# A gram matrix of the tokens in the first attention, x loaded first, rounding of weights split, other fill counts

## What was changed

The product of values and keys is taken from one matrix. With Xn the normalised tokens, `gram` is Xn^T Xn, with one more column for the sums of the tokens; `key_rows` is gram times the key weights plus the bias terms, and the product of the value weights with it, plus a second product for the value bias, is what `p_fold` held before. Keys and values of single tokens are not made any more. The products are accumulated as soon as each tile is normalised; two of the first four tiles are normalised by ScalarE. The transposes stay, since y needs them, but stand beside the chain. Both halves of x are sent before the first pack of weights. ScalarE clears four of the eight key pads in its early waits, rounds the first half of the weights in this stage and the second half in the expert layer. The end of the stage doesn't wait for the later weights; the expert loop waits for them before its first down product. Some fill counts change.

```diff
-    FILL_RANK, FILL_TABLE, FILL_GROUP, FILL_WEIGHTS, FILL_X, FILL_SECOND, FILL_LOOP = (5, 5, 1, 2, 3, 2, 3) if T == TILES else (3, 5, 1, 2, 6, 1, 1)
+    FILL_RANK, FILL_TABLE, FILL_GROUP, FILL_WEIGHTS, FILL_X, FILL_SECOND, FILL_LOOP = (6, 7, 1, 3, 3, 2, 3) if T == TILES else (3, 5, 1, 2, 6, 1, 1)
-        FILL_MAX = 3
+        FILL_MAX = 2
```

```diff
+EARLY_PADS = 4
+ROUNDS, ROUNDED_FIRST = 4, 2
+def round_weights(nc, c, n):
+    at = slice(n * E // ROUNDS, (n + 1) * E // ROUNDS)
+    nc.scalar.activation(c.w_high[:, at], c.w_in[:, at], ACT.Copy).then_inc(c.w_rounded, 1)
+    def zero_keys_by_scalar(self, lo, hi, one, done):
+        for pad in (self.k_pad[0] + self.k_pad[1])[lo:hi]:
+            self.nc.scalar.activation(pad[:], one.broadcast_to([P, N]), ACT.Copy, scale=0.0).then_inc(done, 1)
...
         @block.sync
             sp.dma_start(c.x[:, 0:CT, :], io["x"][:, 0:CT, :]).then_inc(x_in[0], 16)
+            sp.dma_start(c.x[:, CT:, :], io["x"][:, CT:, :]).then_inc(x_in[1], 16)
             sp.dma_start(first_in.all[:], io["pack_first"]).then_inc(first_here, 16)
-            sp.dma_start(c.x[:, CT:, :], io["x"][:, CT:, :]).then_inc(x_in[1], 16)
...
-            sp.wait_ge(later_in, 16 * 3)
...
         @block.scalar
-            for u, (lo, hi) in enumerate(HALVES):
-                norm.root(act, range(lo, hi), u + 1)
+            padded.zero_keys_by_scalar(0, 2, warm[:, 0:1], zeroed)
+            norm.root(act, range(0, CT), 1)
+            act.wait_ge(inverted, 1)
+            for t in range(CT - BY_SCALAR, CT):
+                norm.apply_by_scalar(xn[:, t, 0:D], t).then_inc(xn_by_scalar, 1)
+            padded.zero_keys_by_scalar(2, 3, warm[:, 0:1], zeroed)
+            norm.root(act, range(CT, TILES), 2)
+            padded.zero_keys_by_scalar(3, EARLY_PADS, warm[:, 0:1], zeroed)
             for u, (lo, hi) in enumerate(HALVES):
                 act.wait_ge(xt_ready, u + 1)
                 nc.scalar.activation(xnt[:, lo * P:hi * P], p_t[u][:], ACT.Copy).then_inc(xnt_ready, 1)
-            act.wait_ge(vkwo_ready, 1)
-            nc.scalar.activation(vk_wo[:], p_fold[:, 1], ACT.Copy).then_inc(vkwo_copied, 1)
-            act.wait_ge(fold_ready, 1)
-            nc.scalar.activation(fold[:], p_fold[:, 2], ACT.Copy).then_inc(fold_copied, 1)
-            for n in range(W_CHUNKS):
-                at = w_chunk(n)
-                act.wait_ge(w_here[n], 16)
-                nc.scalar.activation(c.w_high[:, at], c.w_in[:, at], ACT.Copy).then_inc(w_high, 1)
+            act.wait_ge(product_ready, FOLD)
+            nc.scalar.activation(fold[:], p_fold[:, 2], ACT.Copy).then_inc(product_kept, 1)
+            act.wait_ge(c.w_here[0], 16)
+            for n in range(ROUNDED_FIRST):
+                round_weights(nc, c, n)
...
         @block.vector
-            for n in range(TILES):
-                dve.wait_ge(kv_ready, n + 1)
-                if n >= 4:
-                    dve.wait_ge(vk_ready, n - 3)
-                nc.vector.tensor_tensor(kv[n % 4][:], p_kv[n % 2][:, 0:2 * D], bkv, ALU.add).then_inc(kv_copied, 1)
+            own.wait(own.did(nc.vector.tensor_scalar(all_bk[:], bkv[:, 0:D], float(N // P), None, ALU.mult)))
+            dve.wait_ge(product_ready, GRAM)
+            nc.vector.tensor_copy(gram[:], p_gram[:, 0:D + 1]).then_inc(product_kept, 1)
+            dve.wait_ge(product_kept, GRAM_KEPT)
+            total = gram[:, D:D + 1]
+            nc.vector.scalar_tensor_tensor(out=bias_rows[:], in0=wkv[:, 0:D], scalar=total, in1=all_bk[:],
+                                           op0=ALU.mult, op1=ALU.add).then_inc(product_kept, 1)
+            dve.wait_ge(product_ready, KEYS)
+            nc.vector.scalar_tensor_tensor(out=key_rows[:], in0=bkv[:, 0:D], scalar=total, in1=p_keys[:, 0:D],
+                                           op0=ALU.mult, op1=ALU.add).then_inc(product_kept, 1)
             dve.wait_ge(fold_here, 16)
-            dve.wait_ge(vk_ready, TILES)
-            nc.vector.tensor_tensor(vk[:], p_fold[:, 0], mask, ALU.mult).then_inc(vk_masked, 1)
-            dve.wait_ge(fold_copied, 1)
+            dve.wait_ge(product_ready, VK)
+            nc.vector.tensor_tensor(vk[:], p_fold[:, 0], mask, ALU.mult).then_inc(product_kept, 1)
+            dve.wait_ge(product_ready, VKWO)
+            nc.vector.tensor_copy(vk_wo[:], p_fold[:, 1]).then_inc(product_kept, 1)
+            dve.wait_ge(product_kept, FOLD_KEPT)
...
         @block.tensor
+            def gram_of(t):
+                return nc.tensor.matmul(p_gram[:, 0:D + 1], xn[:, t, 0:D], xn[:, t, :], start=t == 0, stop=t == TILES - 1)
+            def turn(t):
+                return nc.tensor.transpose(p_t[t // CT][:, t % CT * P:(t % CT + 1) * P], xn[:, t, 0:D], c.ident)
             pe.wait_ge(warmed, 1)
             keep_warm(nc, p_y[0][:].rearrange("p t d -> p (t d)"), warm[:], WARM_FIRST)
+            for t in range(CT - BY_SCALAR):
+                pe.wait_ge(xn_ready, t + 1)
+                gram_of(t)
+            for t in range(CT - BY_SCALAR, CT):
+                pe.wait_ge(xn_by_scalar, t - (CT - BY_SCALAR) + 1)
+                gram_of(t)
             pe.wait_ge(first_here, 16)
+            for t in range(CT):
+                last = turn(t)
+            last.then_inc(xt_ready, 1)
             fill(nc, c, p_spare, FILL_FIRST)
-            for u, (lo, hi) in enumerate(HALVES):
-                if u:
-                    fill(nc, c, p_spare, 1)
-                pe.wait_ge(xn_ready, u + 1)
-                for t in range(lo, hi):
-                    last = nc.tensor.transpose(p_t[u][:, (t - lo) * P:(t - lo + 1) * P], xn[:, t, :], c.ident)
-                last.then_inc(xt_ready, 1)
-            for n in range(TILES):
-                pe.wait_ge(xnt_ready, n // CT + 1)
-                if n >= 2:
-                    pe.wait_ge(kv_copied, n - 1)
-                nc.tensor.matmul(p_kv[n % 2][:, 0:2 * D], xnt[:, n * P:(n + 1) * P], wkv,
-                                 start=True, stop=True).then_inc(kv_ready, 1)
-                if n >= 1:
-                    vk_of(n - 1)
-            vk_of(TILES - 1)
+            for t in range(CT, TILES):
+                pe.wait_ge(xn_ready, t - BY_SCALAR + 1)
+                last = gram_of(t)
+                if t == TILES - 2:
+                    turn(CT)
+            last.then_inc(product_ready, 1)
+            turn(CT + 1)
+            pe.wait_ge(product_kept, GRAM_KEPT)
+            nc.tensor.matmul(p_keys[:, 0:D], gram[:, 0:D], wkv[:, 0:D], start=True, stop=True).then_inc(product_ready, 1)
+            turn(CT + 2)
+            turn(CT + 3).then_inc(xt_ready, 1)
+            pe.wait_ge(product_kept, BIAS_ROWS)
+            nc.tensor.matmul(p_fold[:, 0], bkv[:, D:2 * D], bias_rows[:], start=True, stop=False)
+            pe.wait_ge(product_kept, KEYS_KEPT)
+            nc.tensor.matmul(p_fold[:, 0], wkv[:, D:2 * D], key_rows[:], start=False, stop=True).then_inc(product_ready, 1)
             fill(nc, c, p_spare, 1)
...
+            if first:
+                act.wait_ge(c.w_here[1], 16)
+                for n in range(ROUNDED_FIRST, ROUNDS):
+                    round_weights(nc, c, n)
...
             if first:
+                dve.wait_ge(c.w_rounded, ROUNDS)
                 split_weights(2)
...
+                    if first and done == 0:
+                        pe.wait_ge(c.later_in, 16 * 3)
```

More of the change, by code:

```diff
@@ L244, in zero @@
             self.nc.gpsimd.memset(hid[:, HID:], 0.0).then_inc(done, 1)
+    def zero_keys_by_scalar(self, lo, hi, one, done):
+        for pad in (self.k_pad[0] + self.k_pad[1])[lo:hi]:
+            self.nc.scalar.activation(pad[:], one.broadcast_to([P, N]), ACT.Copy, scale=0.0).then_inc(done, 1)
     def zero_by_scalar(self, done):
         one = self.c.ident[:, 0:1]
-        for pads in self.k_pad:
-            for pad in pads:
-                self.nc.scalar.activation(pad[:], one.broadcast_to([P, N]), ACT.Copy, scale=0.0).then_inc(done, 1)
+        self.zero_keys_by_scalar(EARLY_PADS, 2 * GH, one, done)
         for t in range(TILES):
@@ L266, in attention_a @@
         wq, wo, bq, bo, mask = (fold_in[n] for n in ("wq_a", "wo_a", "bq_a", "bo_a", "head_mask"))
-        xn = s.sb("xn", [P, TILES, D])
+        xn = s.sb("xn", [P, TILES, D + 1])
         xnt = s.sb("xnt", [P, N])
-        kv = [s.sb(f"kv{n}", [P, 2 * D]) for n in range(4)]
+        gram = s.sb("gram", [P, D + 1])
+        all_bk = s.sb("all_bk", [P, D])
+        bias_rows = s.sb("bias_rows", [P, D])
+        key_rows = s.sb("key_rows", [P, D])
         vk = s.sb("vk", [P, P])
@@ L276, in attention_a @@
         p_t = [s.psum(f"p_t{u}", [P, CHUNK]) for u in range(2)]
-        p_kv = [s.psum(f"p_kv{n}", [P, 512]) for n in range(2)]
+        p_gram = s.psum("p_gram", [P, 512])
+        p_keys = s.psum("p_keys", [P, 512])
         p_fold = s.psum("p_fold", [P, 4, D])
@@ L288, in attention_a @@
         xnt_ready = s.sem("xnt_ready")
[L289 to L296, removed]
+        xn_by_scalar = s.sem("xn_by_scalar")
```

(59 more changed lines are left out.)

## The program it belongs to

```python
qkv = (x @ w_qkv.T + b_qkv).reshape(b, n, 3, dh, h)
q, k, v = ...                                   # (b, h, n, dh), h = 8, dh = 16
attn = jnp.einsum('bhik,bhjk->bhij', q, k)
out = jnp.einsum('bhik,bhkj->bhij', attn, v)
return out.transpose(0, 2, 1, 3).reshape(b, n, d) @ w_o.T + b_o
```

## Where the time went without the edit

| | before |
|---|---|
| time, median of 3 | 320.93 us (320.28 to 321.93) |
| the profiled execution's own time | 318.6 us |
| its span, slowest core (core 1) | 316.8 us |
| spans of cores 0 to 7 | 314.0, 316.8, 313.1, 316.3, 315.7, 311.1, 314.8, 310.3 us |
| granted clock of cores 0 to 7 | 0.989, 0.984, 0.989, 0.994, 0.983, 0.999, 0.984, 1.0 |
| TensorE products busy | 299.1 us (94%) |
| VectorE busy | 211.4 us (67%) |
| ScalarE busy | 184.0 us (58%) |
| fills and warm-up of the helper on line 152 into `f_bank` | 120 instructions, 34.0 us |

### One profiled run, no edit

One profiled execution on the slowest core, in us unless ns is written; L12 is line 12 of the kernel. 1 busy time (PEld: TensorE's weight loads), 2 busy tenths in 40 slices (PEclk: granted clock), 3 DMA queues, 4 the chain that ended last, 5 costly groups with the idle time before them and its releaser, 6 DMA issues. The chain is left out here.

```text
span 316.8 us, 6158 instructions; the slowest of 8 cores (310.3 to 316.8 us)
## 1 busy us (share of the span) xinstructions
PE 299.1 (94%) x2042; PEld 230.9 (73%) x2042; DVE 211.4 (67%) x589; ACT 184.0 (58%) x370; POOL 55.4 (18%) x73
## 2 busy tenths in 40 slices
PE   8999799899999999988999999999999998899994
PEld 3766588899999977546666666676766566689993
DVE  3658975458676657598979787988881158245763
ACT  2147971666554525588477768676668731366651
POOL 0400033443321001036000103000000001544100
PEclk9999967999999999999999999999999999999999
DMA  7992001101000000003000300110000010111000
GB/s 191 305 326 91 1 8 35 33 28 33 19 25 20 2 0 0 0 2 69 0 2 2 66 2 0 37 33 2 3 0 2 1 35 0 41 35 34 19 2 33
DMA packets 4125, 12.17 MB, mean 38 GB/s; under 512 B 1056, under 2 KB 1696, under 8 KB 3840
## 3 DMA queue, kind: packets, MB, share of 16 engines
q1 hardware_dynamic: 2880, 9.30, 10.1%
q0 software_dynamic: 1216, 2.49, 2.8%
HBM read 9.16 MB, written 1.05 MB: 32 GB/s over the span
## 5 line engine op out<-in xcount | busy, mean ns | idle before, releaser
L1236 DVE TENSOR_REDUCE s_row_max<-s_bank 128x1 f32<-128x512 f32 x128 | 80.6, 684 | 14.4 <-PE s_bank L1366 14.3
L1175 ACT ACTIVATE s_prob<-s_bank 128x512 f32<-128x512 f32 x128 | 69.0, 608 | 30.9 <-PE s_bank L1396 30.2
L1396 PEld LDWEIGHTS s_bank<-s_q_st,k_pad 128*128 128x128 f32 x256 | 43.0, 189 | 17.3 <-ACT s_prob L1175 9.3
L1396 PE MATMUL s_bank<-s_q_st,k_pad 128*128 128x256 f32 x256 | 55.3, 305 | 0.2 <-ACT s_prob L1175 0.2
L1366 PE MATMUL s_bank<-k_pad,s_q_st 128*128 128x512 f32 x128 | 52.4, 422 | 1.9 <-DVE s_row_max L1236 1.5
L620 POOL DMA_INDIRECT f_x_slot<-x_rows,f_x_index x38 | 36.4, 959 | 86.0 <-DVE f_x_index L753 41.2
L878 PE MATMUL f_bank<-w_high,f_x_parts 128*128 x152 | 38.7, 338 | 0.0
L1409 PE MATMUL s_bank<-s_prob,v_all 128*32 128x256 f32 x512 | 34.3, 385 | 0.4 <-ACT s_prob L1175 0.4
L152 PE MATMUL f_bank<-pack_first 128*128 128x256 f32 x120 | 34.0, 420 | 0.4 <-issue 0.4
L905 PE MATMUL f_bank<-w_out,f_turned 128*128 x228 | 32.3, 278 | 1.8 <-DVE both L800 1.7
L658 ACT ACTIVATE f_turned<-f_bank 128x512 f32<-128x512 f32 (+2 forms) x44 | 23.7, 538 | 16.4 <-PE f_bank L894 16.0
(11 more groups left out here) (172 smaller groups left out, 399.2 us busy)
## 6 DMA issues: line engine op xcount, KB each, us to landing
w_in<-in_w_in SPq DMA_DIRECT2D x2, 1408.0 KB, 13.2
w_out<-in_w_out SPq DMA_DIRECT2D x2, 768.0 KB, 17.7
k_pad<-s_k_st SPq DMA_DIRECT2D x12, 128.0 KB, 2.4
pack_b<-in_pack_b SPq DMA_DIRECT2D x1, 777.0 KB, 19.6
f_x_slot<-x_rows,f_x_index POOLq DMA_INDIRECT x38
x<-in_x SPq DMA_DIRECT2D x2, 256.0 KB, 3.8
x_rows<-both SPq DMA_DIRECT2D x2, 256.0 KB, 2.0
pack_first<-in_pack_first SPq DMA_DIRECT2D x1, 320.0 KB, 3.2
```

The lines of the kernel that those rows point to most:

```text
L1175: nc.scalar.activation(prob[n % (2 * GH)][:].rearrange("p a q -> p (a q)"), e_bank(n)[:], ACT.Exp, scale=SCALE).then_inc(exp_done, 1)
L1236: nc.vector.reduce_max(row_max[u % 2][:, t, h, half:half + 1], p_s[n % RING][:], AX_X).then_inc(max_done, 1)
L1396: last = nc.tensor.matmul(e_bank(n)[:, a * UQ:(a + 1) * UQ], k_pad[g % 2][h][:, first:first + P], q_st[g][:, at:at + UQ], start=True, stop ...
```

## Measured

The edit saved 3.0% of the run time.

| | before | after |
|---|---|---|
| time, median | 320.61 us (319.28 to 321.93, 4 runs) | 310.79 us (310.40 to 311.28, 4 runs) |
| ratio | | 0.9695, 95% interval 0.9651 to 0.9738 |
| the profiled execution's own time | 318.6 us | 310.4 us |
| its span, slowest core | 316.8 us (core 1) | 308.6 us (core 4) |
| granted clock, lowest and highest core | 0.983, 1.0 | 0.999, 1.0 |

The kernel became faster by 9.8 us, against 5.5 us forecast. Run once more beside the kernel before, the changed kernel took 311.46 us against 318.13, a ratio of 0.9786 (0.9714 to 0.9858): the kernel before itself varies from 316.5 to 321.9 us, the changed one from 310.4 to 312.3.

The account below looks back on a forecast made before the run. TensorE and VectorE waiting for each other in the first attention was taken to hold up all later stages, with a lowered clock in the routing: 320.9 - 3.5 - 2.0 = 315.4 us, 8 times in 10 between 311.5 and 319.5.

Parts of the forecast that it names:

- The first term: First attention: the new chain ends the sum 3.0 us earlier and the reciprocal's 0.44 us wait goes; 3.5 us in sum.
- the clock: Routing, 34 to 40 us: new fills in TensorE's idle time may end the dip; some 4 us, half counted, 2 us.
- the chain of products: First attention: products straight from normalised tokens; matrix done near 13.1 us, sum near 15.2 instead of 18.24, 3.0 us earlier.
- The 0.44 us: First attention: rounding halves no longer stand before the next root, which held the reciprocal up by 0.44 us.
- loads of later weights: End of the first attention: these loads leave it; they were not what ended it, so no gain was counted.
- The rival: New chain leaves TensorE gaps; a second 6 us dip over routing and expert loop gives 323.4 us; slower given 0.06.

## Looking back

### Why the prediction was too cautious: two terms too small, one wait overlooked

**The main cause.** The first attention ends earlier, on a stage end that doesn't wait for the later loads, and the routing behind it keeps TensorE's full clock in the first profile. From slowest core to slowest core the expert layer starts 4.0 us earlier (28.10 to 24.12), and the way from there to its loop takes 22.27 us instead of 25.59. Over all cores the layer starts at 23.4 us in the mean instead of 29.0, and its routing takes 22.3 to 22.4 us on every core, where it took up to 26.0. The shorter chain needs the moved wait: with the wait for the later weights put back, the changed kernel took 317.14 us instead of 311.46. The fills, products whose result nobody reads, matter beside them: with the old counts put back it took 314.37 us.

**Where the missing 4.3 us lie.** The forecast gain of 5.5 us was 3.5 for the first attention and 2.0 for the clock; 9.8 was measured. The first term measured 4.0 and the second 3.3; 0.9 came behind the loop's start, for which nothing was counted. The remaining 1.6 us are no effect of the change that the profiles show: the kernel before took 320.61 us in its timed executions and 318.6 in the profiled one from which the terms were read. Beside the second run of the changed kernel it took 318.13, and the gain was 6.7 us.

**Right: the chain of products.** The prediction built the new chain from durations of the old one: TensorE free at about 8.9 us, the matrix done near 13.1, the sum at 15.2, 3.0 us earlier. On the changed kernel's slowest core the first gram started at 8.84 us, the matrix was ready to copy at 12.74, and the sum ended at 14.51, 3.7 us earlier. The 0.44 us for which VectorE's reciprocal waited for ScalarE, which before the change rounded all weights inside the first attention, went as forecast: the next reciprocal has no wait in the trace.

**Too small: 3.5 us for the first attention, read from one core.** That core, core 1, was the slowest, but its second half of x landed early: the statistics of it started at 6.61 us. On cores 3 and 6 they started at 8.21 and 8.48 us, all normalising waited for them, TensorE's clock then fell for a while (0.83 in the mean from 10 to 20 us), and y started at 23.26 and 23.81 us instead of 20.69. The term measured 4.0 us from slowest core to slowest core and 5.6 us in the mean (29.01 to 23.40). Loading x first in the old kernel, with no other edit, brought y to 20.05 us in the mean from 21.60, and 1.8 us of time; the remaining 3.7 us to 16.35 are put down to the new chain and its earlier normalising, an inference from traces, since they were not run alone. In the changed kernel the load order no longer matters as much: sent behind the pack again, the time was 311.84 us and y no later.

**Wrong in size: the clock, 4 us counted as half.** The prediction saw TensorE's idle time in the routing, the lower clock behind it and the room for the new fills, put an end of the dip at some 4 us and counted half. In the first profile of the changed kernel all of the dip went: 1.00 in every stretch of the routing on all eight cores, and 3.3 us on the slowest. With the old counts back TensorE was on two cores again busy for 3.99 of 6 us and on a third for 4.07, these three then ran at 0.57 to 0.59 for 12 us, and the kernel lost 2.9 to 3.6 us. The other profiles bear this out. With the old counts 7 of 24 cores (kernel before, old counts put back, x first alone) took 25.6 us or more from the layer's start to the loop. With the new counts (both runs of the changed kernel, its loads in the old order, the new counts in the kernel before) none of 32 did; three of them took 23.7 to 23.8, each with a shorter dip. The run with the wait put back stands apart, since there TensorE stood idle ahead of the fills.

**Overlooked: the wait that stood next in line.** The prediction said that the loads of later weights were not what ended the stage. True of the kernel before, whose stage ended at 28.1 us on the slowest core with its last load landing near 25.5 (on all cores these loads land between 25 and 27). But the new chain is done by 23 to 24 us, so the loads would have ended it. Put back, the wait cost 5.3 to 5.7 us: the latest core's expert layer starts 2.1 us later (26.5 against 24.4), and TensorE, idle for 2.5 us or more, goes to the lower level on most cores, which makes the slowest routing 26.5 us. So the moved wait was no side issue but a condition of the first term. Since the change moves the wait, this gap in the reasoning didn't itself move the number.

**The rival.** Gaps in the new chain were to bring a second dip and 323.4 us. In the first profiled execution no core showed one, and in the second one core had a short dip that took it 23.8 us to the loop; the chain's waits on TensorE are short (0.35 us ahead of the key product).

**What the clock followed.** The lower level stood behind idle time in most cases: a mean of 0.52 for 9 us after 2.5 us of idle time with the wait put back, 0.59 for 4 us on core 6 of before after 2.65 us. But idle time doesn't decide alone. Cores 1 and 7 of before were both busy for some 3.99 of the 6 us from 34 to 40; core 1 then had 0.63 and core 7 kept 1.00. And in the second run of the changed kernel one core fell to 0.55 after 4 us without idle time. So the fills are shown to lower the number of dips, and what decides on a single core stays open. Of TensorE's two levels, 1.2 and 2.4 GHz, the Trainium skill's page "TensorE: Matmul & The Clock Gate", section "What's actually happening", says that the default state is throttled and activity releases the throttle. The dips behind idle time agree with it; the one after 4 us of work doesn't follow from it.

**What stays open.** The split rounding, the early clearing of pads, `FILL_MAX` and the chain were not run by themselves. Cores without a dip took 22.3 us to the loop before the change and after it, so rounding and pads didn't shorten the routing where the clock was full. The 0.9 us behind the loop's start were not followed: the first expert loop took 56.9 to 58.2 us to its last weight product in both profiles, and from the loop's start to the end of the span one die gained (cores 0 to 3, 261.4 to 263.3 us before and 260.4 to 261.4 after) what the other lost (260.4 to 260.5 before and 262.2 to 263.3 after).

### What to carry to other kernels

When one core's trace gives the sum, look at the same two or three starts on every core: the first attention became shorter by 5.6 us in the mean and 8.5 on the worst core here, where the sum from one core gave 3.5. Before a chain is shortened, list every wait that ends its stage with the time at which each is met; the next one caps the gain, and idle time of TensorE in it can be paid twice, as it was here: 2.1 us as a wait and more as a lower clock in the work that followed. Here fills whose result nobody reads, put into such idle time, were worth 2.5 to 3.6 us.

### What the runs showed of the hardware

A third clock, between the two levels. No core of the first profiled executions of either kernel had it, but every later profile shows 0.81 on some or all cores, in the routing or shortly ahead of it. In the second run of the changed kernel core 5 had, in stretches:

```profile
20.00:26.00 6.00, 5.70 (x25) 3.54 (x23) 4.45 (x24) 3.20 (x10) 0.00 (x0) 0.85 0.74 248
26.00:32.00 6.00, 6.00 (x31) 5.40 (x32) 5.76 (x34) 5.97 (x7) 0.00 (x0) 0.81 0.13 48
```

There all four cores of its die had it for some 12 to 15 us, and those of the other die for some 4. Here this was cheap: from y to the weight table's products core 5 took 23.8 us against 23.1 in the first run of the changed kernel, whose clock was 1.00. The Trainium skill's page "TensorE: Matmul & The Clock Gate", section "Seeing it yourself", names a peak-current limit that takes a whole die to 13/16 of the clock. The level agrees with it, 13/16 being 0.81. The whole die doesn't always: in the run of the kernel before with the new fill counts, cores 2 and 3 had 0.81 while cores 0 and 1 of the same die were granted 1.00 from 20 to 45 us.
